# Message stage of a graph network: the sums and the turns change places in TensorE's order

## The edit

In PE's step the block of the sums now stands ahead of the block of the turns. The order was gathers, turns, sums, z and is gathers, sums, turns, z. The waits move with their blocks.

```diff
                     mm.then_inc(a_gathered, 1)
+                if live(9):
+
+                    g, k, q = n - 9, (r - 9) % 2, (r - 9) % RING
+                    pe.wait_ge(onehot_ready, g + 1)
+                    pe.wait_ge(msg_ready, g + 1)
+                    if live(9 + 2):
+
+                        pe.wait_ge(added, 2 * (g - 1))
+                    for i in range(2):
+                        mm = pe.matmul(ps_agg[k][0:BIN, i * D:(i + 1) * D], onehot[:, q % 3, i, :], msgs[k][:, i, :],
+                                       start=True, stop=True)
+                    mm.then_inc(part_ready, 1)
                 if live(6):
                     g, k, q = n - 6, (r - 6) % 2, (r - 6) % RING
                     pe.wait_ge(norm_ready, g + 1)
...
                     tr.then_inc(rows_turned, 1)
-                if live(9):
-
-                    g, k, q = n - 9, (r - 9) % 2, (r - 9) % RING
-                    pe.wait_ge(onehot_ready, g + 1)
-                    pe.wait_ge(msg_ready, g + 1)
-                    if live(9 + 2):
-
-                        pe.wait_ge(added, 2 * (g - 1))
-                    for i in range(2):
-                        mm = pe.matmul(ps_agg[k][0:BIN, i * D:(i + 1) * D], onehot[:, q % 3, i, :], msgs[k][:, i, :],
-                                       start=True, stop=True)
-                    mm.then_inc(part_ready, 1)
                 if live(7):
```

## The computation

```python
x = jnp.concatenate((hi, hj, d2), axis=-1)
msg = jax.nn.silu(x @ mW1 + mb1)
msg = _layer_norm(msg, ln_g, ln_b)
msg = jax.nn.silu(msg @ mW2 + mb2)
agg = jax.ops.segment_sum(msg, ei, num_segments=h.shape[0])
```

## Baseline

| what | value |
|---|---|
| time, median of 3 runs (lowest to highest) | 2565.94 us (2563.83 to 2569.85) |
| the profiled execution: its time, its span | 2565.64 us, 2563.9 us |
| groups of the message stage | 419 |
| 1100 to 1500 us, all of it message stage: TensorE instructions | 2825, of 24 per step: 3.40 us per step |
| the same stretch: busy PE, ACT, DVE, POOL | 398.05, 364.66, 337.17, 291.08 us |
| the same stretch: granted TensorE clock | 1.00 |
| sums, whole kernel: count, mean of one | 1676, 379 ns |
| turns, whole kernel: count, mean of one | 1676, 284 ns |

### Its profile

One profiled execution on the slowest core, in us unless ns is written; L12 is line 12 of the kernel. 1 busy time (PEld: TensorE's weight loads), 2 busy tenths in 40 slices (PEclk: granted clock), 3 DMA queues, 4 the chain that ended last, 5 costly groups with the idle time before them and its releaser, 6 DMA issues. The chain is left out here.

```text
span 2563.9 us, 56273 instructions
## 1 busy us (share of the span) xinstructions
PE 1934.6 (75%) x13310; PEld 1771.9 (69%) x13311; DVE 1876.9 (73%) x5582; ACT 1687.6 (66%) x3541; POOL 1572.0 (61%) x1690
## 2 busy tenths in 40 slices
PE   0000498004999999999999999999999969829980
PEld 0000387003999999999999999999998857719980
DVE  9996276023888888888888888888888737737766
ACT  5431021014999999999999999999998725418860
POOL 0006777746777777777777777777777416745660
PEclk9999999556999999999999999999999989959995
DMA  5000144004444443333344434434445564444548
GB/s 168 0 0 9 48 144 131 6 12 134 119 117 111 119 116 117 114 117 117 112 118 116 117 113 118 117 112 119 115 117 111 60 192 137 138 130 132 160 141 302
DMA packets 172180, 286.78 MB, mean 112 GB/s; under 512 B 36711, under 2 KB 95103, under 8 KB 171828
## 3 DMA queue, kind: packets, MB, share of 16 engines
q0 software_dynamic: 60672, 139.93, 19.8%
q1 hardware_dynamic: 102372, 137.91, 18.5%
q10 hardware_dynamic: 9040, 7.85, 1.0%
HBM read 222.33 MB, written 63.01 MB: 111 GB/s over the span
## 5 line engine op out<-in xcount | busy, mean ns | idle before, releaser
L1090 POOL DMA_INDIRECT landed<-b_rows,dst_row x838 | 815.5, 973 | 243.5 <-issue 230.4
L1222 PE MATMUL ps_z<-w_hi,t_hi 128*128 128x256 f32 x1676 | 547.4, 327 | 0.1
L1246 DVE TENSOR_TENSOR node_rows<-node_rows,ps_agg 126x256 f32 x838 | 350.3, 418 | 213.0 <-PE ps_agg L1209 211.4
L1223 PE MATMUL ps_z<-w_lo,t_hi 128*128 128x256 f32 x1676 | 468.9, 280 | 0.0
L1224 PE MATMUL ps_z<-w_hi,t_lo 128*128 128x256 f32 x1676 | 468.2, 279 | 0.0
L1130 ACT ACTIVATE rows<-rows,shift,rstd_m 128x256 f32<-128x256 f32 x838 | 455.4, 597 | 0.0
L1209 PE MATMUL ps_agg<-msgs,onehot 128*126 128x256 f32 x1676 | 430.4, 379 | 0.0
L481 POOL DMA_INDIRECT sorted_edges<-pay,place x245 | 241.0, 984 | 278.9 <-DVE place L828 199.3
L1148 ACT ACTIVATE t_hi<-ps_rt 128x512 fp32r<-128x512 f32 x419 | 250.2, 597 | 125.5 <-PE ps_rt L1197 125.0
L1222 PEld LDWEIGHTS ps_z<-w_hi,t_hi 128*128 128x128 f32 x1676 | 316.2, 189 | 12.6 <-DVE t_lo L1299 1.1
L1223 PEld LDWEIGHTS ps_z<-w_lo,t_hi 128*128 128x128 f32 x1676 | 315.9, 188 | 10.7
(11 more groups left out here) (318 smaller groups left out, 3774.8 us busy)
## 6 DMA issues: line engine op xcount, KB each, us to landing
onehot_t<-tile_words SPq DMA_DIRECT2D x209, 252.0 KB
x_e<-by_expert SPq DMA_DIRECT2D x56, 260.0 KB, 2.9
landed<-b_rows,dst_row POOLq DMA_INDIRECT x838
y_back<-y_rows SPq DMA_DIRECT2D x49, 252.0 KB
b_rows<-b_out SPq DMA_DIRECT2D x50, 126.0 KB
u_rows<-u_out SPq DMA_DIRECT2D x50, 126.0 KB
xh_rows<-xh_out SPq DMA_DIRECT2D x50, 126.0 KB
u_row_up<-u_rows SPq DMA_DIRECT2D x50, 126.0 KB
```

Source lines behind the costliest of these rows:

```text
L1090: nc.gpsimd.indirect_dma_start(landed[r % LAND][:, i, :], None, dram["b_rows"], bass.IndirectOffsetOnAxis(ap=dst_row[:, r, i:i + 1], axis= ...
L1222: pe.matmul(z, t_hi[:, k, i, c, :], w2_hi[:, c, :], start=(c == 0), stop=False)
L1223: pe.matmul(z, t_hi[:, k, i, c, :], w2_lo[:, c, :], start=False, stop=False)
L1246: nc.vector.tensor_tensor(sums, sums, ps_agg[r % 2][0:BIN, i * D:(i + 1) * D] .rearrange("p (o f) -> p o f", o=1), ALU.add).then_inc(added, 1)
```

## A guess before measuring

A ScalarE-TensorE loop, no engine alone, was taken to bound the message stage; a new 3.57 us loop would add 71 to 100 us over 419 steps. With the lower end taken: 2636 us, between 2595 and 2672 us.

## On the chip

The kernel now needs 8.1% more time.

| | before | after |
|---|---|---|
| time, median | 2565.34 us (4 runs) | 2775.07 us (4 runs) |
| ratio, 95% interval | | 1.0814 [1.0798, 1.0829] |
| span of the profiled execution | 2563.9 us | 2773.0 us |
| TensorE instructions, 1100 to 1500 us | 2825 | 2454 |
| mean step of the message stage (24 instructions) | 3.40 us | 3.91 us |

The changed kernel is 210 us slower, 8.1%. The mean step is 24 x 400 us over the instructions in the stretch. (24 per step: the trace records each of the two sums as two instructions, so sums, gathers and turns have four each and z has twelve.) The step grew by 0.514 us; times 419 steps that is 215 us, so the message stage holds all of the loss.

A forecast was written before the change was run, and what follows sets the result against it.

The forecast's parts named there:

- which ring ruled before: Message stage before the change: norm, turns, t_hi, silu and seed form a loop between ScalarE and TensorE, 3.33 us per step.
- a second ring: Message stage after the change: seed, gathers, sums, turns, t_hi and next seed become the longest chain of waits, 3.57 us.
- the length of that ring: Sum of seven pieces from one seed's end to the next: 3.57 us, 0.24 above 3.33 and 0.17 above 3.40.
- the term for the sums: TensorE, sums' start at 1206.21 to z at 1206.88: the sums were said to hold it for 0.67 us.
- the lower end: Of 71 to 100 us added over 419 steps, 71 was taken, from 0.17 us against the mean step of 3.40.
- may pack a little closer: TensorE's gathers and sums might take less time together than their added pieces; a reason for choosing 71 us.
- the earlier sums buy VectorE nothing: Sums reach VectorE earlier, but it already waits in every step and z's t_lo comes in time: no gain.
- The way to the other side: Gathers and sums pack behind the seed, steps smooth from 3.40 towards 3.33 us: about 2540 us; faster by over 0.2%: 0.06.

## Review

### Why the prediction was wrong

The mechanism was right and the size was not: 71 to 100 us more were forecast, with 2636 us as the likeliest time and 2672 as the upper bound, and 2775.07 us came, 210 us more, three times the likeliest loss.

The names: the seed is ScalarE's write of landed rows into PSUM, to which TensorE's gathers add; the norm is ScalarE's work on the rows that TensorE's turns transpose; `t_hi` is ScalarE's copy of the turned rows; the silu reads the gathered rows. A ring is a chain of waits through several engines that comes back to its start.

**Main cause of the measured outcome: the sums now stand between the gathers and the turns on a ring that goes from ScalarE's seed through gathers, sums and turns to t_hi, silu and the next seed. It takes 3.93 us where the mean step was 3.40 us.** In the changed kernel TensorE waited for the seed in every step (0.34 us idle) while ScalarE waited for the turns (0.86 us idle). With the changed order of TensorE kept and the seed alone moved ahead of t_hi in ScalarE's step, which opens the ring, the kernel took 2571.79 us, the time of before (ratio 1.0004, 95% interval 0.9995 to 1.0014). With the sums moved ahead of the gathers, which takes them off the ring and leaves them ahead of the turns, it took 2552.57 us.

**Right: which ring ruled before.** Norm, turns, t_hi, silu, seed, 3.33 us, was said to set the step, and ScalarE waited for the turns 88 times in 300 us of the kernel before, once in each step. In the changed kernel the norm ends 0.71 us before the turns start and no longer counts; in the kernel with the sums ahead of the gathers it ends at 1303.29, the turns start at 1303.35, and the step is 3.37 us. That TensorE alone would need much less is not shown: with the seed moved ahead of t_hi in the kernel before, which opens this ring, the kernel took 2594.29 us instead of less, with a new wait of the seed for its DMA.

**Right: a second ring becomes the longest, through exactly these pieces.** Each is found in the trace after, and together they close at 3.93 us.

**Wrong: the length of that ring, 3.57 us; it is 3.93 us.** By piece, forecast and measured in the trace after (inside TensorE from start to start, but the turns to their end):

| piece | forecast | measured | how |
|---|---|---|---|
| seed's end to gathers | 0.05 | 0.14 | 1304.57 to 1304.71 |
| gathers | 0.57 | 0.61 | to 1305.32 |
| sums | 0.67 | 0.96 | to 1306.28 |
| turns | 0.66 | 0.60 | to 1306.88 |
| to t_hi | 0.04 | 0.04 | to 1306.92 |
| t_hi to seed | 0.97 | 0.97 | to 1307.89 |
| seed | 0.61 | 0.61 | to 1308.50 |

**The step that failed is the term for the sums, 0.67 us, which measured 0.96 us**: 0.29 of the 0.36 us that were missing, 122 us over 419 steps. The start of the gathers and the gathers themselves add 0.09 and 0.04 us, and the turns give 0.06 back. The term was read as the distance from the start of the sums to the start of z's first product, 1206.21 to 1206.88. But z's first product lasts 0.47 us in the record, and one of its kind in a steady stream 0.28 us. The products behind it in the kernel before:

```profile
1207.19 0.28 PE L1223 MATMUL ps_z<-w_lo,t_hi 128*128 128x256 f32 x1
1207.31 0.28 PE L1224 MATMUL ps_z<-w_hi,t_lo 128*128 128x256 f32 x1
1207.42 0.28 PE L1222 MATMUL ps_z<-w_hi,t_hi 128*128 128x256 f32 x1
```

From the first to the second it is 0.31 us, and 0.12 from there on, so the first one's record begins some 0.19 us earlier than the stream would have it, while the sums' record still runs. The ends, though modelled, say the same: the turns ended at 1206.37 and the sums at 1206.21 + 1.03 = 1207.24, 0.87 us later. So 0.20 us was in the rows that the forecast used, and was not counted to the sums. In the kernel with the sums ahead of the gathers the same is seen one place on: a gather of 0.47 us behind the sums, and 0.28 us for the next.

The Trainium skill, "Perfetto Trace Analysis", section "Tensor Engine Instruction (MATMUL, LD_WEIGHTS)", states that a TensorE record starts when the data prefetch begins and not when the array executes, and that its end is estimated. By that rule the start of the next product is no measure of when the one before is done; this case's 0.47 beside 0.28 us agrees.

The other 0.1 us of the term appears where sums stand behind gathers and ahead of turns. With one of the two sums left there, the distance to the turns was 0.53 us and not 0.96: 0.43 us a sum and 0.10 us besides. What makes the 0.10 us isn't settled.

**Half right: the lower end was taken.** Its working, the new ring against the mean step of 3.40 us and not against the old ring of 3.33, fits: the mean step after is 3.91 us, so ScalarE's extra work adds nothing to the new ring, and (3.93 - 3.40) x 419 = 222 us is near the 210 us that came. The other reason given, that gathers and sums "may pack a little closer", was wrong. They pack less closely: 0.14 us from the seed's end to the gathers, where 0.05 was taken over from the norm's end to the turns, and 0.61 us for the gathers where 0.57 was forecast. The 0.57 was counted from the first weight load at 1205.04; the first product itself started at 1205.16, while the trace after has the two at 1304.70 and 1304.71.

**Right: the earlier sums buy VectorE nothing.** VectorE waited for the sums for 42.7 us in 1000 to 1300 us after, and for 43.6 us before.

**The way to the other side** (the old ring still rules, uneven steps grow smoother, 2540 us) did not come, but it is nearly what the sums do when they stand ahead of the gathers: 2552.57 us, 15 us less than the kernel before; where these 15 us come from was not tested.

### What to carry to other kernels

In a software pipeline with fixed orders on several engines, list the rings (chains of waits that come back to their start) that pass through each block, with the slack of each, before moving it. A block of 0.9 us cost nothing ahead of the gathers, where TensorE would for the most part have waited anyway, and half a microsecond a step one place later, between a wait for ScalarE and the product for which ScalarE waits. When such a ring closes, the cure can lie in the other engine's order, as the seed's move showed. Take the length of a TensorE block from end to end, or between starts in a steady stream, and not to the start of a following product whose record is longer than its kind's. Even so allow for a new place: 0.1 us of the sums' 0.96 us came only where they went.

### What the hardware showed that was not expected

- The first product behind the full-precision sums is recorded with 0.47 us where its kind in a stream has 0.28 us, whether it is a z product or a gather.
- A sum (a plain f32 product with 256 columns) holds TensorE for 0.43 us, and the z products (fp32r operands, 256 columns too) follow each other at 0.12 us: one sum costs as much as three to four of them, at a granted clock of 1.00 for both.
- From ScalarE's seed to the first gather it is 0.14 us, from ScalarE's norm to the first turn 0.05 to 0.06 us. The gathers alone read their operand at an address from registers; that this is the reason was not tested.
- Asking for the seed earlier in ScalarE's step, ahead of t_hi and the silu, exposed a wait for the gathered rows of its DMA (21.5 us in 300 us of the kernel with the order of before). That kernel was 0.9% slower though ScalarE had had idle time to fill; whether the wait is the whole reason was not tested.
